# Three of nine taps of a depthwise 3x3 convolution on TensorE, as products with diagonal matrices

### What does this kernel compute?

```python
fft_feat = jnp.fft.rfft2(xn.astype(jnp.float32), norm='ortho')
mag = jnp.abs(fft_feat) + 1e-08
phase = jnp.arctan2(fft_feat.imag, fft_feat.real)
fgn_in = jnp.concatenate([mag, phase], axis=1)                 # 128 channels
local = hardswish(dwconv3(conv1x1(fgn_in, fgn_l1_w), fgn_dw_w))  # 32 channels, 3x3 by channel
gate = jax.nn.sigmoid(conv1x1(jnp.mean(local, axis=(2, 3), keepdims=True), fgn_gc_w, fgn_gc_b))
filters = conv1x1(local * gate, fgn_head_w, fgn_head_b)
```

### What does the change do?

Taps 3, 4 and 5 of every group go from VectorE to TensorE. GpSimd makes three 128x128 diagonal matrices from the identity and the weights of the taps, once per image. TensorE multiplies them with the shifted inputs, three matmuls that add up in bank 3 or 4, between the local products: those of group g come after the local product of group g+1. VectorE adds the bank as the last step of the group.

```diff
--- before.py
+++ after.py
@@ -235,6 +235,8 @@
         s_dw_taps = sem("s_dw_taps")
         s_act_taps = sem("s_act_taps")
         s_taps_paired = sem("s_taps_paired")
+        s_pe_taps = sem("s_pe_taps")
+        s_diag_made = sem("s_diag_made")
         s_taps_summed = sem("s_taps_summed")
         s_local_relu3 = sem("s_local_relu3")
         s_gate = sem("s_gate")
@@ -750,7 +752,7 @@
             pe.wait_ge(s_borders_zeroed, (im + 1) * 3)
             pe.wait_ge(s_im_abs, (im + 1) * NB2)
             pe.wait_ge(s_half_tan, (im + 1) * NB2)
-            for g in range(NC1):
+            def local(g):
                 if g < NP:
                     pe.wait_ge(s_spectrum_padded[g], (im + 1) * 64)
                 if g >= 2:
@@ -760,6 +762,23 @@
                                   mp[:, 1 + g * C1R:1 + (g + 1) * C1R, q * QY:q * QY + LPW],
                                   start=(q == 0), stop=(q == NQ - 1))
                 i.then_inc(s_local_made, 1)
+
+            def row_taps(g):
+
+                pe.wait_ge(s_local_copied, im * NC1 + g + 1)
+                if g >= 2:
+                    pe.wait_ge(s_dw_taps, dw_count(im, g - 2))
+                n = (CUT[g + 1] - CUT[g]) * QY
+                for j, t in enumerate(ON_PE):
+                    i = pe.matmul(bank(3 + g % 2, n), DIAG[:, j * P:(j + 1) * P], dw_src(g, t), start=(j == 0),
+                                  stop=(j == len(ON_PE) - 1))
+                i.then_inc(s_pe_taps, 1)
+            local(0)
+            pe.wait_ge(s_diag_made, (im + 1) * len(ON_PE))
+            for g in range(1, NC1):
+                local(g)
+                row_taps(g - 1)
+            row_taps(NC1 - 1)
             pe.wait_ge(s_local_sum, im + 1)
             pe.matmul(bank(2, 1), GC[:, :], SM[:, 0:1], start=True, stop=True).then_inc(s_gate_logit, 1)
 
@@ -772,17 +791,21 @@
 
 
         HELPED = (6, 7, 8)
-        N_DVE = T9 - len(HELPED)
+        ON_PE = (3, 4, 5)
+        DIAG = area(25088, len(ON_PE) * P)
+        FIRST_DVE = (0, 1, 2) + HELPED
+        LATER_DVE = (0, 1, 2)
+        N_FIRST, N_DVE = len(FIRST_DVE) + 1, len(LATER_DVE) + 1
 
         def dw_src(g, t):
             return lp[:, CUT[g] + t % 3:CUT[g + 1] + t % 3, t // 3:t // 3 + QY]
 
         def dw_count(im, g, n=None):
 
-            each = T9 + (NC1 - 1) * N_DVE
+            each = N_FIRST + (NC1 - 1) * N_DVE
             if g == 0:
-                return im * each + (T9 if n is None else n)
-            return im * each + T9 + (g - 1) * N_DVE + (N_DVE if n is None else n)
+                return im * each + (N_FIRST if n is None else n)
+            return im * each + N_FIRST + (g - 1) * N_DVE + (N_DVE if n is None else n)
 
         def c_act(act, im):
             a_taps = lambda a, g: a[:, 0:(CUT[g + 1] - CUT[g]) * QY]
@@ -826,19 +849,23 @@
             for g in range(NC1):
                 dve.wait_ge(s_local_copied, im * NC1 + g + 1)
                 out_ = a3[:, CUT[g]:CUT[g + 1]]
-                for t in range(T9 if g == 0 else N_DVE):
+                for n, t in enumerate(FIRST_DVE if g == 0 else LATER_DVE):
                     w = DW[:, t:t + 1]
-                    if t == 0 and g == 0:
+                    if n == 0 and g == 0:
                         dve.tensor_scalar(out_, dw_src(g, t), w, None, ALU.mult).then_inc(s_dw_taps, 1)
                         continue
-                    if t == 0:
+                    if n == 0:
                         dve.wait_ge(s_taps_summed, im * (NC1 - 1) + g)
                         acc = lay3(AT[g % 2][0][:, 0:(CUT[g + 1] - CUT[g]) * QY], QY)
                     else:
-                        dve.wait_ge(s_dw_taps, dw_count(im, g, t))
+                        dve.wait_ge(s_dw_taps, dw_count(im, g, n))
                         acc = out_
                     dve.scalar_tensor_tensor(out=out_, in0=dw_src(g, t), scalar=w, in1=acc, op0=ALU.mult,
                                              op1=ALU.add).then_inc(s_dw_taps, 1)
+                dve.wait_ge(s_pe_taps, im * NC1 + g + 1)
+                dve.wait_ge(s_dw_taps, dw_count(im, g, (N_FIRST if g == 0 else N_DVE) - 1))
+                dve.tensor_tensor(cut(AC, g), cut(AC, g), bank(3 + g % 2, (CUT[g + 1] - CUT[g]) * QY),
+                                  ALU.add).then_inc(s_dw_taps, 1)
                 if g >= 1:
                     swish(g - 1)
             swish(NC1 - 1)
@@ -854,6 +881,10 @@
                                      op0=ALU.mult, op1=ALU.subtract).then_inc(s_head_gated, 1)
 
         def c_pool(pool, im):
+            pool.wait_ge(s_spectrum_padded[0], (im + 1) * 64)
+            for j, t in enumerate(ON_PE):
+                pool.tensor_tensor(DIAG[:, j * P:(j + 1) * P], IDN, DW[:, t:t + 1].broadcast_to([P, P]),
+                                   ALU.mult).then_inc(s_diag_made, 1)
             for g in range(1, NC1):
                 pool.wait_ge(s_act_taps, im * (NC1 - 1) + g)
                 n = (CUT[g + 1] - CUT[g]) * QY
```

### Where does the old version spend its time?

One profiled execution on the slowest core, in us unless ns is written; L12 is line 12 of the kernel. 1 busy time (PEld: TensorE's weight loads), 2 busy tenths in 40 slices (PEclk: granted clock), 3 DMA queues, 4 the chain that ended last, 5 costly groups with the idle time before them and its releaser, 6 DMA issues.

```text
span 25999.8 us, 417659 instructions
## 1 busy us (share of the span) xinstructions
PE 22362.5 (86%) x126340; PEld 17215.7 (66%) x126340; DVE 18617.9 (72%) x22541; ACT 16031.6 (62%) x31745; POOL 15408.6 (59%) x7633
## 2 busy tenths in 40 slices
PE   7898888988889888898888988889888898888888
PEld 6566666666666666666666666666666666666666
DVE  7677776777767777677676676766767667676676
ACT  6565665656656566565665656656566665666656
POOL 6565565655656656566565665655656556566565
PEclk9999999999999999999999999999999999999999
DMA  1111111111111111111111111111111111101111
GB/s 22 38 26 38 25 25 38 26 38 25 25 38 26 38 25 25 38 26 38 25 26 37 27 38 27 25 36 27 38 29 23 36 27 38 31 21 36 29 36 31
DMA packets 952915, 796.01 MB, mean 31 GB/s; under 512 B 70450, under 2 KB 861138, under 8 KB 951604
## 3 DMA queue, kind: packets, MB, share of 16 engines
q1 hardware_dynamic: 951668, 780.04, 13.5%
HBM read 138.57 MB, written 134.22 MB: 10 GB/s over the span
## 4 chain that ended last, share of the span: by engine, by line
PE 45%; DVE 23%; ACT 9%; issue 9%; DMA 5%; SPq 4%; DVEq 2%; POOL 2%; ACTq 0%; POOLq 0%
DVE arena L953 6%; PE ps L369 5%; DVE parts L947 5%; DMA arena<-arena 4%; PE ps L1146 3%; PE ps L337 3%; SPq L1341 3%; DVE ps L500 3%; PE ps L384 2%; PE ps L621 2%; PE ps L1030 2%; PE ps L1190 2%; PE ps L1032 2%; PE ps L420 2%; PE ps L913 2%
## 5 line engine op out<-in xcount | busy, mean ns | idle before, releaser
L993 POOL TENSOR_TENSOR arena<-arena 128x1152 f32<-128x1152 f32 x2080 | 5638.8, 2747 | 558.6 <-ACT arena L981 532.3
L1314 POOL TENSOR_TENSOR parts<-arena,vectors 64x520 fp32r<-64x520 f32 x2048 | 2894.8, 1413 | 3827.8 <-ACT parts L1204 3748.5
L581 POOL TENSOR_TENSOR arena<-arena 128x1024 f32<-128x1024 f32 x2048 | 3975.5, 1976 | 146.7 <-DVE arena L533 146.7
L981 ACT ACTIVATE arena<-ps 128x512 f32<-128x512 f32 (+1 forms) x6240 | 2779.0, 528 | 1640.3 <-DVE arena L953 1268.8
L569 POOL TENSOR_TENSOR arena<-arena 128x1024 f32<-128x1024 f32 x1024 | 2394.2, 2360 | 2064.7 <-ACT arena L447 1804.1
L947 DVE TENSOR_REDUCE parts<-ps 128x128 fp32r<-128x1152 f32 x2080 | 2849.0, 1370 | 379.2 <-PE ps L913 376.2
L913 PE MATMUL ps<-parts 128*128 128x128 f32 x18720 | 2772.9, 294 | 312.3 <-ACT parts L963 299.1
L953 DVE TENSOR_REDUCE arena<-arena 128x128 f32<-128x1152 f32 x2080 | 2842.4, 1367 | 1.0
L1146 PE MATMUL ps<-parts,w_conv 128*128 128x512 f32 x9216 | 2755.3, 445 | 7.6 <-DVE parts L1264 7.6
L913 PEld LDWEIGHTS ps<-parts 128*128 128x128 f32 x18720 | 2490.1, 199 | 343.7 <-ACT parts L963 301.8
L929 PE MATMUL ps<-tables,arena 128*128 128x128 f32 x18720 | 2420.7, 275 | 78.4 <-POOL arena L993 78.4
(11 more groups left out here) (172 smaller groups left out, 48930.5 us busy)
## 6 DMA issues: line engine op xcount, KB each, us to landing
arena<-arena SPq DMA_DIRECT2D x2048, 128.0 KB, 2.5
x_chan<-x_dram SPq DMA_DIRECT2D x512, 256.0 KB, 4.3
out_dram<-x_chan SPq DMA_DIRECT2D x512, 256.0 KB, 3.9
arena<-arena SPq DMA_DIRECT2D x384, 152.0 KB
arena<-arena SPq DMA_DIRECT2D x128, 384.0 KB, 8.4
arena<-arena SPq DMA_DIRECT2D x384, 108.0 KB, 2.7
arena<-arena SPq DMA_DIRECT2D x64, 512.0 KB, 5.1
arena<-arena SPq DMA_DIRECT2D x64, 480.0 KB, 7.1
```

Of the source, the lines that this page charges most:

```text
L581: pool.tensor_tensor(pv[:, r], pb[:, r].unsqueeze(4).broadcast_to(shape), v[:, r].unsqueeze(2).broadcast_to(shape), ALU.mult).then_inc(s_p ...
L981: act.activation(e[:, t0:t0 + n_taps], l[:, t0:t0 + n_taps], ACT.Exp).then_inc(s_filt_exp, 1)
L993: pool.tensor_tensor(d, e, win, ALU.mult).then_inc(s_filt_products, 1)
L1314: pool.tensor_tensor(lay3(XW2[mu % 2], XPW)[part_], x_rows, vec_of("unit")[part_].unsqueeze(2).broadcast_to([C, 4, XPW]), ALU.mult).then_i ...
```

### How long did it take before?

| | us |
|---|---|
| median of 3 runs | 25974.48 (25974.03 to 25987.92) |
| the profiled execution | 26001.89, span 25999.8 |
| busy: PE, DVE, ACT, POOL | 22362.5, 18617.9, 16031.6, 15408.6 |
| one stage c, 376:429 of the first image, busy: PE, DVE, ACT, POOL | 18.23, 32.86, 17.81, 16.33 |
| first copy of a local product there | starts at 386.54 |
| TensorE clock granted in 388:398, and in 424:430 | 1.00, 0.50 |

### What was predicted before the run?

It took the first half's moves, behind GpSimd's remainders, to bound the filter loop's start, with TensorE pacing the groups; remainders ending at 413.9 instead of 416.3 give 2.4 us per image, 77 us in all: 25,900 us, range 25,865 to 25,945.

### Faster or slower?

The kernel needs nearly the same time, 0.26% less.

| | before | after |
|---|---|---|
| median (lowest to highest), 11 runs each | 25987.92 (25967.90 to 25995.24) | 25918.86 (25892.38 to 25927.95) |
| ratio, 95% interval | | 0.9974 (0.9965 to 0.9982) |
| span of the profiled execution | 25999.8 | 25915.2 |

A forecast was written before the change was run, and what follows sets the result against it.

The forecast's parts named there:

- The gain is the earlier start of the moves: Convolution stage: loop waits for first-half moves behind GpSimd's remainders; 5.5 us of VectorE's saving is slack; remainders end 2.4 us earlier.
- The transfers kept their length: Between the first three remainders and the filter loop's first copy: the transfers behind the remainders keep their 13.7 us.
- The gated head moved up: VectorE's path to the gate in the convolution stage: moves up by about 5 us and stays off the end.
- TensorE becomes the engine that sets the pace: Convolution groups: VectorE falls from 6.1 to about 4 us; TensorE leads with 3.0 local plus 2.1 diagonal products.
- The diagonals cost nothing: Start of the convolution stage: GpSimd is idle when it makes the diagonals, so they add no time.
- The remainders keep their 4.15 us: GpSimd's first three rounding remainders: still take 4.15 us, ending at 413.9 where they ended at 416.3.
- The sum took the stage's gain as the program's: Final sum: 2.4 us per image from the convolution stage, counted as 77 us for 32 images.
- The strongest way to no gain: Convolution stage: half-clock diagonal products, or an add delaying ScalarE's copies 2.5 us per image, leave remainders no earlier; 25,980 us.

### Why the prediction held, and where its sum was off

**The gain is the earlier start of the moves: right, and the main cause.** The prediction said that the filter loop's start is set by the transfers of the convolution's first half, which wait for GpSimd's first three rounding remainders, and that what VectorE saves on its way to the gated head is slack. Over the 32 images the loop starts 2.74 us earlier: at 40.85 us after the first local copy instead of 43.59, because the remainders begin at 23.17 instead of 25.61. That is 88 us for the program, of which 69 remain in the medians. With VectorE's path to the gated head made 4.2 us longer, which put the head nearly back to where it was, the loop started at 40.78 and the kernel took 25899.93 us. With the diagonal products for the last group alone, which frees VectorE after the last pair sum only, the gated head came 1.5 us earlier, the loop started at 43.55 and the kernel took 25966.62 us, ratio 0.9993 (0.9983 to 1.0002). With a first half of two groups instead of three to be moved the loop started at 38.09 and the kernel took 25849.41 us. The transfers kept their length, as predicted: from the first issue to the loop 13.9 us, 13.8 before. The gated head moved up by 4.3 us, where about 5 was put, and stayed off the end.

**TensorE becomes the engine that sets the pace: right to a tenth.** The last local copy was put at 404.6 - 386.5 = 18.1 us after the first and came at 406.86 - 388.72 = 18.14; the last of GpSimd's pair sums was put at 23.2 and ended at 23.22. With taps 3, 4 and 5 left out, products and adds, the remainders began at 20.48 and the kernel took 25883.08 us. So products and adds together hold the remainders back by 2.7 us per image; that it is the products is read from the last local copy, which waits 0.57 us for TensorE in the changed kernel. The diagonals cost nothing, as predicted: three instructions of 0.4 us on GpSimd, and the second local copy came 3.00 us after the first, before and after.

**The remainders keep their 4.15 us: a little short.** They took 3.8, the first of them 990 ns instead of 1342, so the moves came 2.79 us earlier, not 2.4. What differs is where VectorE stands when the first one begins. After the change it has been idle for 1.02 us and starts its tap 0.08 us behind the remainder (411.97 and 411.89); before, it was in the middle of a hardswish when the remainder began at 412.15:

```profile
411.13 1.51 DVE L824 SCALAR_TENSOR_TENSOR arena<-arena 128x416 f32<-128x416 f32 x1
```

With taps 3, 4 and 5 left out a hardswish was running there again, and the remainders took 4.15. Why an instruction that is already running should cost the remainder more is not shown. The two engines do slow each other: three of VectorE's taps of 448 columns in the kernel before, beside the remainders (stretch 412.66:416.80) and behind them (416.80:418.80):

```profile
L840 DVE SCALAR_TENSOR_TENSOR arena<-arena,w_dw 128x448 f32<-128x448 f32 x3 | 4.1, 1379 | 0.1
L840 DVE SCALAR_TENSOR_TENSOR arena<-arena,w_dw 128x448 f32<-128x448 f32 x3 | 2.1, 685 | 0.1
```

The Trainium skill, "GPSIMD Engine Reference", section 1, "Specifications", says that GpSimd shares its SBUF interfaces with VectorE, with contention for VectorE's instructions that read two SBUF inputs; the trace agrees, with 1379 ns for such a tap beside GpSimd and 685 alone.

**The sum took the stage's gain as the program's: the step that failed.** "2.4 us per image, 77 us for 32 images" has no term for what comes behind the loop's start. The right sum, by TensorE's stages, is 2.78 us gained up to the loop, 1.23 given back in the filter loop, 0.86 gained in the last stage and 0.14 in the others. By luck the two missed terms nearly cancel, and the shorter remainders make up for what is left of them: the sum comes to 82 us in the profiled executions and the medians to 69, where 77 was forecast. Of the 19 us between 25,900 and the measured time 13 are in the starting point, where the median of 3 runs lay 13 us below that of 11.

The 1.23 us are TensorE's clock. It is at half (1.2 GHz) when the loop starts, before and after the change, and at full again (2.4 GHz) later. The stage's length follows its place: in images in which it rises about 13 us into the loop the stage takes 193.3 us before the change and 193.0 after, at 15.6 it takes 195.5, at 19.4 it takes 196.1. The rise alone does not give these lengths: the clock falls again ahead of the stage's end, by 6 us in the first and last kind and by 9 us in the middle one. Before the change 30 of 32 images are of the first kind and two of the last. After it there are 12, 13 and 7, and that mix accounts for the 1.23 us. The clock in stretches after the start of the first image's loop (430.4 before, 430.2 after; columns: stretch, length, busy time of each engine, then the clock, as a share of 2.4 GHz, the DMA share and GB/s), before:

```profile
442.00:444.00 2.00, 2.00 (x13) 1.90 (x12) 2.00 (x2) 1.46 (x4) 1.27 (x2) 0.56 0.00 0
444.00:446.00 2.00, 2.00 (x19) 1.92 (x17) 1.09 (x3) 1.08 (x3) 2.00 (x1) 1.00 0.00 0
```

and after:

```profile
442.00:444.00 2.00, 2.00 (x11) 2.00 (x10) 1.99 (x2) 1.33 (x4) 1.27 (x2) 0.50 0.00 0
444.00:446.00 2.00, 2.00 (x13) 2.00 (x11) 0.29 (x1) 0.59 (x2) 1.94 (x1) 0.53 0.00 0
446.00:448.00 2.00, 2.00 (x19) 1.91 (x18) 1.73 (x2) 1.54 (x5) 0.14 (x1) 1.00 0.00 0
```

TensorE has 19 matmuls in 444:446 before the change and 13 after. With idle matmuls that kept TensorE busy until the loop, the clock was full at its start and at half from 2 to 3 us into it until 12 to 13, the stage took 192.3 us in 29 of 32 images and the kernel 25884.58 us. In the one image of that kernel in which the clock did not fall in the loop's first 180 us, the stage took 189.1 us, so the clock costs 3.2 us there in one and the same code. The Trainium skill, "TensorE: Matmul & The Clock Gate", Part 1, says that the gate judges activity in a window that runs freely and does not start with the kernel's work, so that the place of the step depends on where the work falls in it; the traces agree in that the rise comes at different places of one and the same code, 13, 15.6 or 19.4 us into the loop. Why the new start meets the later places more often than the old one is not shown.

**The strongest way to no gain did not come about.** It was put as diagonal products at the half clock or an add that waits and holds ScalarE's copies back by 2.5 us. The products ran at full (six passes of 416 columns in 2.26 us), the add waited up to 0.5 us for them (0.76 in the first group), and the copies lay where they were reckoned.

**The 0.86 us of the last stage** are of two kinds, and the change was made for neither. Up to the stage's 528th matmul 0.5 us come from stalls at a few matmuls, nearly the same in every image, that lie elsewhere when the code has another length: with the last group's taps back on VectorE the stage took 167.99 us instead of 165.83 and the kernel 25960.44 us, with as early a loop start (40.73); with the code's length kept and VectorE's sum made longer it took 165.65. Behind that matmul 0.4 us are TensorE's clock again: in 23 of 31 images before the change and in 13 of 31 after it, it falls to half about 150 us into the stage, and a fall adds 1.7 us or more to the last 68 matmuls. Why it falls less often after the change is not shown. The stretch in question in the first image, before (with a fall) and after (without):

```profile
832.91:836.31 3.40, 3.40 (x10) 0.96 (x8) 1.50 (x2) 0.00 (x0) 0.00 (x0) 0.50 0.01 2
834.94:838.34 3.40, 3.40 (x20) 1.12 (x18) 2.86 (x5) 0.00 (x0) 0.00 (x0) 1.00 0.20 46
```

The traces show the way of a stall, though not the whole of its cause. In the changed kernel's fourth image, 74 us into the last stage, TensorE waits for VectorE, VectorE for ScalarE, and ScalarE for a transfer of rows:

```profile
3179.49 0.86 ACT L1235 ACTIVATE parts<-arena 128x780 fp32r x1 [1.24 <-DMA arena<-arena]
3182.76 1.12 PE L1143 MATMUL ps<-x_chan,tables 128*128 x2 [0.83 <-DVE arena L1154]
```

While these rows are moved, a packet of 16 KB of a queue that the profile calls "instruction" passes too, in every image at 68 us into the stage; before the change it passes at 77 to 78 us, and the stall lies at 84. A smaller stall of the changed kernel, 46 us into the stage, is the longer the longer the packet ahead of it takes (correlation 0.84 over 28 images). But the kernel with the last group back on VectorE has a stall of 0.9 us at 103 us with no such packet near. The Trainium skill, "Runtime: NRT & Kernel Launch", section "Instruction fetch mechanics", says that a taken branch out of the fetched code stalls until it is fetched; no run here shows that of TensorE, which waits for VectorE at the stalls looked at, and whether the packets cause them was not tested.

### What carries over to other kernels?

Find the wait that ends last where the stage hands over, here a transfer and not the busiest engine, and count a saving only as far as it moves that; then look for the engine that receives the work, since it can set the new pace. For a start that moves by a few microseconds, add a term for TensorE's clock behind it: per image it took back 1.2 of 2.8 us. Differences of about 40 us in 26,000 between kernels whose code has another length need the times and the granted clock of each stage before they are read as the edit's effect.

### What was not expected of the hardware?

- The same loop takes 193, 195.5 or 196.1 us in images in which the clock rises 13, 15.6 or 19.4 us into it, and 189.1 in one in which it was full from the start. With taps 3, 4 and 5 left out the rise came between, at 14.2 to 15.6 us, and the loop took 193.7 to 195.5.
- 21 idle matmuls per image, 416 columns each, did not cost time but saved about 34 us (25884.58 against 25918.86), and the clock still fell for ten microseconds, 2 to 3 us into the loop, though TensorE had work in that time.
- A few instructions more or less in one stage moved the start of single matmuls in another, untouched one by up to 1 us each, mostly at the same place in every image.
- A third fewer bytes in twelve transfers shortened the way from first issue to first use from 13.9 to 12.5 us only, with the issues alone at 7.65 us.
